# Moving both layer-norm applications from VectorE to GpSimd in a fused attention and FFN layer

### What is the reference?

```python
def _layernorm(x, axis=-1, eps=1e-05):
    m = jnp.mean(x, axis=axis, keepdims=True)
    v = jnp.var(x, axis=axis, keepdims=True)
    return (x - m) / jnp.sqrt(v + eps)

# attention: q, k, v = low-rank maps of x per head
scores = jnp.einsum('bqhd,bkhd->bhqk', q, k) / DH ** 0.5
attn = jax.nn.softmax(scores, axis=-1)
out = jnp.einsum('bhqk,bkhd->bqhd', attn, v)
# FFN, with weights w_int / 127
h = jax.nn.silu(gate) * up
y = jnp.einsum("bsh,dh->bsd", h, wd)
# layer
x = _layernorm(x + attention(x))     # norm 0
x = _layernorm(x + ffn(x))           # norm 1
```

### What does the change do?

GpSimd applies both norms. Each of its four instructions takes one tile, subtracts the mean and multiplies by 1/sqrt(var), both held as one value for each partition, as VectorE's four did. They stand directly behind the instruction that makes 1/sqrt(var): for norm 1 between the tile sums of the heads 0 to 3 and of the heads 4 to 7, for norm 0 at the end of GpSimd's step. VectorE's eight instructions a step are gone. The same semaphores tell TensorE (x1_done) and the store (y_done).

```diff
@@ GpSimd
+            def apply_norm(batch, rows, norm, done):
+                pool.wait_ge(rstd_done[norm], batch.n + 1)
+                pool.sem_inc(apply_begun, 1)
+                for t in range(T):
+                    last = nc.gpsimd.tensor_scalar(rows[:, t, :], rows[:, t, :], mean_var[norm][:, t, 0:1],
+                                                   rstd[norm][:, t:t + 1], ALU.subtract, ALU.mult)
+                last.then_inc(done, 1)
+
             def step(a, b, c, d, a_next):
                 if b:
                     for h in range(GH):
                         add_tiles(b, h)
                 if d:
                     inverse_deviation(d, 1)
+                    apply_norm(d, x1[d.par], 1, y_done)
                 if b:
                     add_tiles(b, GH)
...
                 if b:
                     inverse_deviation(b, 0)
+                    apply_norm(b, x1[b.par], 0, x1_done)
@@ VectorE
-            def apply_norm(batch, rows, norm, done, tiles=range(T)):
-                if tiles[0] == 0:
-                    dve.wait_ge(rstd_done[norm], batch.n + 1)
-                for t in tiles:
-                    last = v.tensor_scalar(rows[:, t, :], rows[:, t, :], mean_var[norm][:, t, 0:1], rstd[norm][:, t:t + 1],
-                                           ALU.subtract, ALU.mult)
-                if tiles[-1] == T - 1:
-                    last.then_inc(done, 1)
-
             def step(a, b, c, d):
                 for slot in range(H + LAG):
-                    if c and slot == 0:
-                        apply_norm(c, x1[c.par], 0, x1_done)
...
                             if slot == 5 and i == 1:
                                 aggregate(d, 1)
-                            if slot == 6:
-                                apply_norm(d, x1[d.par], 1, y_done, half)
```

More of the change, by code:

```diff
@@ L236, in build @@
         split_begun = sem("split_begun")
+        apply_begun = sem("apply_begun")
         LAG = 3
```

### Where does the old version spend its time?

One profiled execution on the slowest core, in us unless ns is written; L12 is line 12 of the kernel. 1 busy time (PEld: TensorE's weight loads), 2 busy tenths in 40 slices (PEclk: granted clock), 3 DMA queues, 4 the chain that ended last, 5 costly groups with the idle time before them and its releaser, 6 DMA issues.

```text
span 2097.3 us, 34795 instructions
## 1 busy us (share of the span) xinstructions
PE 1887.3 (90%) x10136; PEld 1204.1 (57%) x10136; DVE 1767.0 (84%) x2801; ACT 1257.0 (60%) x2218; POOL 1536.4 (73%) x1222
## 2 busy tenths in 40 slices
PE   6889999998999999999999999998999999999976
PEld 4446655556655556655556665555665555665545
DVE  7788888888888988888888888888888888888945
ACT  2666656557656656656656656656656656656642
POOL 1687787787787787787787777787777787787783
PEclk9899999999999999999999999999999999999998
DMA  2000000000000000000000000000000000000000
GB/s 75 21 21 31 21 31 31 20 20 30 20 30 30 20 20 30 20 30 30 20 20 30 20 30 30 20 20 30 20 30 30 20 20 30 20 30 20 10 21 21
DMA packets 19378, 53.63 MB, mean 26 GB/s; under 512 B 5136, under 2 KB 6800, under 8 KB 19344
## 3 DMA queue, kind: packets, MB, share of 16 engines
q1 hardware_dynamic: 19344, 53.19, 7.2%
HBM read 36.41 MB, written 16.78 MB: 25 GB/s over the span
## 4 chain that ended last, share of the span: by engine, by line
PE 43%; DVE 37%; issue 13%; ACT 3%; POOL 3%; DVEq 1%; SPq 0%; POOLq 0%; DMA 0%; ACTq 0%
DVE row_max L899 13%; DVE x L956 10%; PE ps_s L480 8%; PE ps_st L588 7%; PE ps_s L588 7%; PE ps_o L512 6%; DVE g_stack L892 4%; PE ps_st L494 3%; DVE stats L941 3%; PE ps_o L542 3%; DVE x L935 2%; PE ps_m L460 2%; PE ps_o L608 2%; POOL rstd L365 2%; PE ps_m L468 1%
## 5 line engine op out<-in xcount | busy, mean ns | idle before, releaser
L732 ACT ACTIVATE probs<-ps_st 128x512 f32<-128x512 f32 x1024 | 572.0, 606 | 308.8 <-PE ps_st L494 306.2
L899 DVE TENSOR_REDUCE row_max<-ps_s 128x1 f32<-128x512 f32 x1024 | 659.6, 685 | 65.9 <-PE ps_s L480 59.3
L350 POOL TENSOR_TENSOR tile_sum<-tile_sum,probs 128x512 f32<-128x512 f32 x512 | 655.8, 1281 | 46.7 <-POOL tile_sum L346 0.5
L480 PE MATMUL ps_s<-k_stack,g_stack 128*128 128x512 f32 x1024 | 447.5, 459 | 67.2 <-DVE row_max L899 59.8
L356 POOL TENSOR_TENSOR hid_lo<-hid,hid_hi 128x512 fp32r<-128x512 f32 x192 | 265.8, 1385 | 265.3 <-ACT hid_hi L760 265.3
L494 PE MATMUL ps_st<-g_stack,k_stack 128*128 128x512 f32 x1024 | 437.5, 449 | 14.2 <-ACT probs L732 8.6
L956 DVE TENSOR_SCALAR x<-x,mean_var,rstd 128x256 f32<-128x256 f32 x256 | 318.6, 1295 | 55.3 <-POOL rstd L365 54.4
L480 PEld LDWEIGHTS ps_s<-k_stack,g_stack 128*128 128x128 f32 x1024 | 198.5, 197 | 271.8 <-DVE row_max L899 236.3
L346 POOL TENSOR_TENSOR tile_sum<-probs 128x512 f32<-128x512 f32 x256 | 331.7, 1296 | 13.6 <-ACT probs L732 13.6
L494 PEld LDWEIGHTS ps_st<-g_stack,k_stack 128*128 128x128 f32 x1024 | 194.5, 193 | 202.8 <-ACT probs L732 154.7
L512 PE MATMUL ps_o<-probs,x_b 128*32 128x512 f32 x2048 | 273.0, 606 | 3.5 <-DVE x L982 1.8
(11 more groups left out here) (101 smaller groups left out, 2236.7 us busy)
## 6 DMA issues: line engine op xcount, KB each, us to landing
x_a<-in_L_attn_x SPq DMA_DIRECT2D x32, 512.0 KB, 3.2
x_b<-in_L_attn_x SPq DMA_DIRECT2D x32, 512.0 KB, 3.2
out_x<-x SPq DMA_DIRECT2D x32, 512.0 KB, 2.6
raw_gate<-in_L_ffn_w_gate SPq DMA_DIRECT2D x1, 768.0 KB, 6.7
raw_up<-in_L_ffn_w_up SPq DMA_DIRECT2D x1, 768.0 KB, 8.5
raw_down<-in_L_ffn_w_down SPq DMA_DIRECT2D x1, 768.0 KB, 9.8
vk<-in_L_attn_Vk SPq DMA_DIRECT2D x4, 32.0 KB, 2.0
bv_rows<-in_L_attn_bv SPq DMA_DIRECT2D x1, 128.0 KB, 5.0
```

The source lines that it names most:

```text
L350: last = nc.gpsimd.tensor_tensor(total, total, probs[:, h, k, :], ALU.add)
L480: mm(ps_s[:, i % 2, :], g_stack[:, h, q * P:(q + 1) * P], k_stack[:, h, :], start=True, stop=True).then_inc(s_ready, 1)
L732: nc.scalar.activation(probs[:, h, k, :], ps_st[:, i % 2, :], ACT.Exp).then_inc(exp_done, 1)
L899: v.tensor_reduce(row_max[:, q, h:h + 1], ps_s[:, i % 2, :], AX.X, ALU.max).then_inc(max_done, 1)
```

### How fast was the old version?

| | before |
|---|---|
| median of 3 runs | 2099.93 us (2099.5 to 2101.21) |
| the profiled execution | 2097.3 us span |
| PE (TensorE matmul) busy | 1887.3 us, 90% |
| DVE (VectorE) busy | 1767.0 us, 84% |
| POOL (GpSimd) busy | 1536.4 us, 73% |
| ACT (ScalarE) busy | 1257.0 us, 60% |
| one step, 1/sqrt(var) of norm 0 to the next (1058.2 to 1120.9 us on the chain) | 62.7 us |
| chain that ended last, by engine | PE 43%, DVE 37%, issue 13%, ACT 3%, POOL 3% |
| on that chain: row maxima (L899) | 13% |
| on that chain: the writes of x at L956, both norm applications | 10% |

### What happened to the run time?

The kernel now needs 3.3% more time.

The kernel became slower: 2169.43 us (2168.09 to 2170.11, four runs) against 2100.38 us (2099.5 to 2101.21, four runs), a ratio of 1.033 with a 95% interval of 1.0315 to 1.0345. The profiled execution spans 2167.3 us. The forecast was 1935 us, in a range of 1895 to 2000 us.

A forecast was written before the change was run, and what follows sets the result against it. VectorE's norm applications, at the step head and in slot 6, were taken to lie on the chain that ended last. Gains of 122 and 54 us, together 176 us, gave 1924 us; 11 us for new waits made it 1935 us, range 1895 to 2000.

The forecast's parts named there:

- the 1.74 us: At the head of a step, TensorE's idle time until norm 0 is applied; claimed to go, 54 us over 31 heads.
- The price on GpSimd: Norm's form on GpSimd: 0.3 to 0.5 us a 256-column tile, 1.2 to 2.0 us for four, scaled from 1046 ns.
- The forecast's own rival: Two values per partition make a GpSimd tile cost 1.4 us or more: about 2110 us; chance of slower 0.05.
- GpSimd's wait for the variance of norm 1: In GpSimd's step: covers its first application; the second delays sums of heads 4 to 7, costing perhaps tenths of a microsecond.
- The gain of slot 6: Slot 6 without norm 1 on VectorE shrinks from 8.09 to 3.9 us: 4.2 us a step, 122 us over 29 steps.
- the 3.9 us that was assumed: Length of slot 6 after the change: about 3.3 us left on VectorE, a little more for ScalarE and the matmuls.

### Why was the prediction wrong?

**What bounds the kernel.** It was said that VectorE's applications stand on the path at the head of a step and in slot 6. That was right: slot 6, the stretch in which norm 1 was applied, went from 8.09 to 5.05 us once VectorE's instructions were gone, and TensorE no longer waited for VectorE at the head. But it then waited 1.49 us for GpSimd there, where it had waited 1.74 us, so that the 1.74 us did not go as forecast.

**The price on GpSimd: the step that failed.** A tile of 256 columns was put at 0.3 to 0.5 us on GpSimd, by scaling down an instruction of the x split that takes 1046 ns for 1024 columns. It measured 1221 ns, and four of them 4.84 us in place of 1.2 to 2.0 us. The scaling by columns was sound and the operation was not: the x split multiplies twice, the norm subtracts and multiplies. In one kernel that ran the forms side by side, 256 columns multiplied twice took 410 ns, just as estimated; 1024 columns took 1052 ns with two multiplications and 3632 ns with a subtraction and a multiplication, constants in both. The forecast's own rival blamed the two values per partition for a possible high price. They are a small part of it: with constants and the same two operations the tile still took 1072 ns. Whether the subtraction or the mix of two operations is dear stays open.

The Trainium skill's GPSIMD Engine Reference says (section 4.1) that one-input operations run at roughly line rate on this engine. The 0.84 ns a column of the two multiplications agree, the 3.33 ns of the norm's form do not, and the measurement decides. The same page (section 7, on kernels written for this engine's cores) gives 4 cycles for each element on a float32 dependent chain; at the 1.2 GHz of its section 1 that makes, as an estimate, 3.33 ns, the measured figure, but no run here shows that this is what happens inside the instruction.

**What followed from the price.** It was said that GpSimd's wait for the variance of norm 1 covers one application, and that the other delays the tile sums of the heads 4 to 7 by about as much as the sums had to spare, at a cost of some tenths of a microsecond a step. With 1.2 to 2.0 us for each that comes out; with 4.84 us it does not. GpSimd works with hardly a gap from 1/sqrt(var) of norm 0 through two applications and 24 adds to the last sum, 43.1 us in place of 37.0 us, and its old wait of 4 to 5 us for the variance is used up. TensorE would have reached those sums 39.3 us after 1/sqrt(var), in place of 43.5 us. So sums that used to be ready 6.5 us early came 3.8 us late, and TensorE stood idle for 3.82 us. **This is the main cause of the slower kernel: GpSimd's two applications lie in line ahead of the tile sums that TensorE needs.** It is shown from both sides. With norm 1's application moved behind the last sums, the same work and the same 1221 ns a tile, the kernel took 2032.31 us, 137 us less than the changed kernel's 2169.43 us and 3.2% less than the one before. With each application replaced by one instruction of 1045 ns at the same places (the normalization left out), it took 1955.51 us. The 137 us are not the price of the wait alone: in the late order VectorE waits up to 3.1 us a step, 61.4 us in all, for GpSimd's split of the hidden tiles.

**Why it is a loss and not a draw.** The wait of 3.82 us by itself only eats what the shorter slot and head and the faster slots behind them give, some 4.2 us. The loss comes behind it: after the idle time TensorE's granted clock is 0.50 and 0.54, its lower level of 1.2 GHz, for most of 6 us, and the first eight gate matmuls take 3.46 us where they took 2.10 us. From the last sums to the next 1/sqrt(var) a step takes 21.7 us in place of 19.2 to 19.9 us, while the stretch ahead of them is 0.4 us shorter. With the sums in time (norm 1 behind them) those matmuls took 2.10 us again, and the mean granted clock of the whole run was 0.988 in place of 0.942. The kernel before was not free of this: its mean was 0.968, with a stretch of 3.2 us at 0.50 in the step read above. No run has the wait without the low clock, so how the loss divides between them is read from the rows and not shown by an experiment. The slow matmuls were in no part of the forecast; its rival, a tile of 1.4 us or more, was priced at about 2110 us, and a tile of 1.22 us gave 2169 us.

**The gain of slot 6.** It was put at 4.2 us and measured 3.04 us. The slot did not shrink to the 3.9 us that was assumed: VectorE now waits 1.51 us in it for TensorE's scores, which come behind a block of eight matmuls of 1.06 us. Over 29 steps the difference is some 34 us. The kernel with the cheap instruction took 1955.51 us, with 1.05 us for an application, where the forecast had 1935 us with 1.2 to 2.0 us for one: even at the assumed price the forecast was about 20 us too low, though inside its range.

**The two halves are not additive.** Norm 0 alone on GpSimd took 2115.91 us, 16 us more than before, norm 1 alone 2089.61 us, 10 us less, both 69 us more. Norm 0's application stands ahead of GpSimd's wait for the variance of norm 1 and is covered by it: alone, it causes no wait for the last sums. Norm 1's stands behind that wait and delays the sums in full: alone, it makes TensorE wait 2.53 us. Together the first uses up the wait and the second finds nothing to spare. The loss of norm 0 alone most likely has another source: GpSimd's instructions of 2.4 us on 1024 columns slide to the place where VectorE negates the row maxima, and the two small instructions for that took 59.9 us in all in place of 27.4 us. No run has this effect alone. The Trainium skill's page SBUF — State Buffer (section Who interferes with whom) states that a VectorE tensor_scalar in a two-port mode and a GpSimd instruction exclude each other for the whole instruction; the trace agrees, as the VectorE tensor_scalar that takes 182 ns at its shortest took 1.22 us and ended within 0.04 us of GpSimd's, but it does not show the mode of the instruction.

### What carries over to other kernels?

A duration may be scaled by columns only within the same operations: on GpSimd look for a row with the same pair of operations, or measure it, before work is moved there. Then walk GpSimd's own order from the moved work to the next thing that another engine waits for; what isn't needed soon, like the application of norm 1, goes behind that, not ahead of it. A wait of 2.5 to 4 us on TensorE is to be priced with the slow matmuls behind it, here about another 2 us a step.

### What did the runs show of the hardware?

- GpSimd's tensor_scalar in float32 costs 3.33 ns a column for a subtraction and a multiplication, and 0.84 ns for two multiplications; values per partition add about 75 ns each to an instruction (1072, 1147 and 1221 ns for 256 columns with none, one and two of them). Other pairs of operations were not tried.
- VectorE did the norm's form on 256 columns in 405 ns at its shortest, but in 1426 ns at the median of the kernel before, beside GpSimd's adds of 1.3 us. Moving it to GpSimd at 1221 ns therefore cost the head nothing (4.84 in place of 5.38 us), although the engine that does it is three times slower when left alone.
- After an idle time of 3.82 us TensorE's granted clock was at 0.50; after one of 2.53 us, with norm 1 alone on GpSimd, it was too. In the kernel before it was at 0.50 from 1090.00 to 1093.20 us, behind waits of 1.36 and 0.36 us only, so short waits are not always free of it.
